# The last rows of T at the end of the first factorisation: copies from PSUM in rounds in place of a transfer

**Profiler page.** One profiled execution on the slowest core, in us unless ns is written; L12 is line 12 of the kernel. 1 busy time (PEld: TensorE's weight loads), 2 busy tenths in 40 slices (PEclk: granted clock), 3 DMA queues, 4 the chain that ended last, 5 costly groups with the idle time before them and its releaser, 6 DMA issues.

```text
span 1040.4 us, 28820 instructions
## 1 busy us (share of the span) xinstructions
PE 920.8 (89%) x11675; PEld 709.2 (68%) x11675; DVE 788.5 (76%) x2870; ACT 545.6 (52%) x1098; POOL 304.1 (29%) x256
## 2 busy tenths in 40 slices
PE   4799999999999697689898848767899999999998
PEld 1467777777786576577796646656677777777766
DVE  6778788787769999988598989694666666666663
ACT  5578788787855443223344321202555655665673
POOL 4354535445421000000000000004764464464340
PEclk9899999999999898879999868888999999999999
DMA  5344556647327553244600000583433344243131
GB/s 160 75 102 123 130 145 186 156 96 157 98 102 233 174 134 94 64 126 112 173 23 3 5 3 5 153 194 86 103 91 102 72 112 102 72 112 93 41 81 62
DMA packets 170648, 108.03 MB, mean 104 GB/s; under 512 B 79152, under 2 KB 163504, under 8 KB 169904
## 3 DMA queue, kind: packets, MB, share of 16 engines
q1 hardware_dynamic: 153616, 89.35, 34.1%
q10 hardware_dynamic: 16896, 16.78, 5.2%
HBM read 44.96 MB, written 37.75 MB: 79 GB/s over the span
## 4 chain that ended last, share of the span: by engine, by line
PE 35%; DVE 12%; issue 2%; POOL 1%; DMA 1%; ACT 0%; SPq 0%; POOLq 0%; DVEq 0%
PE ldl_work L2129 11%; PE ldl_work L2117 10%; DVE lane_matrix L1180 3%; DVE ldl_rank_one L1173 3%; PE ldl_work L2099 2%; PE ldl_work L1421 1%; PE ldl_work L2090 1%; PE ldl_work L2083 1%; PE ldl_work L2082 1%; PE ldl_work L1695 1%; PE ldl_work L2069 1%; PE ldl_work L1444 1%; DVE ldl_odd_row L1162 1%; DVE lane_rows L1206 1%; DVE ldl_lane_dinv L1167 1%
## 5 line engine op out<-in xcount | busy, mean ns | idle before, releaser
L447 DVE TENSOR_TENSOR ffn_h_rest<-ffn_ps_h,ffn_h_high 128x512 f16<-128x512 f32 x128 | 86.4, 685 | 55.2 <-ACT ffn_ps_h L632 54.7
L1879 POOL TENSOR_TENSOR T<-T,out_bv_rows 128x512 f32<-128x512 f32 x16 | 20.3, 1270 | 365.3 <-DMA out_bv_rows<-in_bqkv 365.3
L631 ACT ACTIVATE ffn_h_high<-ffn_ps_h,b_columns 128x512 f16<-128x512 f32 x128 | 87.9, 687 | 64.7 <-PE ffn_ps_h L713 64.2
L727 PE MATMUL ffn_ps_y<-w_ternary,ffn_h_high 128*128 128x256 f16 x512 | 118.5, 274 | 0.0
L727 PE MATMUL ffn_ps_y<-w_ternary,ffn_h_rest 128*128 128x256 f16 x512 | 118.4, 273 | 0.0
L2129 PE MATMUL ldl_work<-w_ternary,ldl_panels 128*128 128x256 f16 x512 | 118.2, 273 | 0.0
L713 PE MATMUL ffn_ps_h<-ffn_xT_high,w_ternary 128*128 128x512 f16 x256 | 98.5, 385 | 10.3 <-DVE ffn_h_rest L447 10.2
L713 PE MATMUL ffn_ps_h<-ffn_xT_rest,w_ternary 128*128 128x512 f16 x256 | 98.3, 384 | 0.0
L2117 PE MATMUL ldl_work<-out_xT_high,w_ternary 128*128 128x512 f16 x256 | 97.0, 379 | 0.0
L2117 PE MATMUL ldl_work<-out_xT_rest,w_ternary 128*128 128x512 f16 x256 | 97.0, 379 | 0.0
L632 ACT ACTIVATE ffn_ps_h<-ffn_ps_h,b_columns 128x512 f32<-128x512 f32 x128 | 84.1, 657 | 0.0
(11 more groups left out here) (222 smaller groups left out, 2350.4 us busy)
## 6 DMA issues: line engine op xcount, KB each, us to landing
ffn_x<-in_x SPq DMA_DIRECT2D x16, 512.0 KB, 4.4
x_scratch<-ffn_x_out ACTq DMA_DIRECT2D x16, 512.0 KB, 3.3
aT_scratch<-ffn_aT SPq DMA_DIRECT2D x16, 512.0 KB, 5.2
inv_aT<-aT_scratch SPq DMA_DIRECT2D x16, 512.0 KB, 5.2
T<-x_scratch SPq DMA_DIRECT2D x16, 512.0 KB, 3.8
uT_scratch<-ffn_uT SPq DMA_DIRECT2D x16, 256.0 KB, 5.1
inv_uT<-uT_scratch SPq DMA_DIRECT2D x16, 256.0 KB, 4.3
qT_scratch<-inv_qT SPq DMA_DIRECT2D x16, 256.0 KB, 3.8
```

Source lines behind the costliest of these rows:

```text
L447: nc.vector.tensor_tensor(hl[n % 2][:, f], ps_h[f % 3][:], hh[n % 2][:, f], ALU.subtract).then_inc(hl_done, 1)
L631: nc.scalar.activation(hh[n % 2][:, f], ps_h[f % 3][:], ACT.Gelu, bias=c.b1[:, f:f + 1])
L727: ins = nc.tensor.matmul(ps_y[t % 2][:], part[n % 2][:, f, t * P:(t + 1) * P], c.w2[:, f], start=(f == 0 and part is hh), stop=(f == FC - ...
```

**Timings so far.**

- median of 3 runs: 1039.09 us
- lowest and highest: 1037.74 and 1043.4 us
- the profiled execution's own time: 1042.48 us
- its span in the profile: 1040.4 us
- its mean granted TensorE clock: 0.944
- busy: TensorE, VectorE, ScalarE: 920.8, 788.5, 545.6 us

**Reference program.**

```python
def _L0_attn_ref(x, Wq, bq, Wk, bk, Wv, bv, Wo, bo):
    ...
    def step(carry, qkv):
        A, M = carry
        q, k, v = qkv
        s_t = jnp.sum(k * q, axis=-1, keepdims=True)
        u = k / (jnp.linalg.norm(k, axis=-1, keepdims=True) + EPS)
        Au = jnp.einsum('bij,bj->bi', A, u)
        denom = 1.0 + jnp.sum(u * Au, axis=-1, keepdims=True)
        A = A - jnp.einsum('bi,bj->bij', Au, Au) / denom[..., None]
        z = Au / denom
        alpha = s_t * z
        M = M + jnp.einsum('bi,bj->bij', v, alpha)
        o = jnp.einsum('bij,bj->bi', M, q)
        return ((A, M), o)
...
x = x + 0.5 * _L0_ffn_ref(_layernorm(x, axis=-1), W1, b1, W2, b2)
x = x + _L0_attn_ref(_layernorm(x, axis=-1), ...)
x = x + 0.5 * _L0_ffn_ref(_layernorm(x, axis=-1), W1, b1, W2, b2)
```

**Patch.** In the first factorisation the last block row of T no longer goes through `Y[NW - 1]` and four transfers. TensorE signals after each of the four rounds of its last products. ScalarE and VectorE copy each quarter's part of a bank (32 partitions x 512 floats) straight from PSUM to partitions 96 to 127 of T: of the 16 parts ScalarE takes 2, 2, 3 and 3 in the four rounds, and VectorE 2, 2, 1 and 1. SyncE stores no last rows, and its last wait counts four transfers fewer.

```diff
--- before.py
+++ after.py
@@ -941,7 +941,7 @@
     nd_done = sem("minus_dinv_done")
     stored = sem("stored")
     e.rows_in = [stored] * 4 if first else [sem(f"last_rows_in{q}") for q in range(4)]
-    e.stored, e.all_stored = stored, 16 * (8 * NW if first else 8 * (NW - 1) + 4)
+    e.stored, e.all_stored = stored, 16 * (8 * (NW - 1) + 4)
     if not first:
         W_read = sem("right_sides_read")
         e.last_d_done = last_d_done = sem("last_dinv_done")
@@ -1023,6 +1023,12 @@
         if (r, what) in fill_number:
             eng.wait_ge(emptied, fill_number[r, what] + 1)
 
+    def last_rows(copy, phase, q):
+
+        b = (phase + q) % 4
+        return copy(m.T[block_of(NW - 1), NQ * q + 4 * b:NQ * q + 4 * b + 4],
+                    area(NW, "done")[rows_of(q), 4 * b:4 * b + 4])
+
     def inject_units(i, r, start):
 
         for b, q in bank_order():
@@ -1111,7 +1117,7 @@
                 keep_d(r - 1)
                 if first and r < NW:
                     load_u(sp, r)
-            if first and r:
+            if first and 0 < r < NW:
                 keep_rows(r - 1)
             if not first and r == NW - 1:
                 fetch_q()
@@ -1248,11 +1254,10 @@
                     pr = slice(4 * b, 4 * b + 4)
                     nc.vector.tensor_copy(YR[NW - 1][:, pr], area(NW, what)[:, pr]).then_inc(half_emptied, 1)
                 return
-            v.wait_ge(filled, fill_number[NW, what] + 1)
-            for b in (2, 3):
-                pr = slice(4 * b, 4 * b + 4)
-                i = nc.vector.tensor_copy(Y[NW - 1][:, pr], area(NW, what)[:, pr])
-            i.then_inc(half_emptied, 1)
+            for phase in range(4):
+                v.wait_ge(filled, fill_number[NW, what] + phase + 1)
+                for q in ((2, 3) if phase < 2 else (3,)):
+                    last_rows(nc.vector.tensor_copy, phase, q)
 
         def last_d():
 
@@ -1319,8 +1324,15 @@
                     pr = slice(4 * b, 4 * b + 4)
                     copy(m.W[block_of(NW - 1), pr], work[rows_of(0), pr]).then_inc(emptied, 1)
                 return
+            if r == NW:
+                for phase in range(4):
+                    act.wait_ge(filled, fill_number[r, what] + phase + 1)
+                    for q in ((0, 1) if phase < 2 else (0, 1, 2)):
+                        i = last_rows(copy, phase, q)
+                i.then_inc(emptied, 1)
+                return
             act.wait_ge(filled, fill_number[r, what] + 1)
-            for b in range(2 if r == NW else 4):
+            for b in range(4):
                 pr = slice(4 * b, 4 * b + 4)
                 if what == "done":
                     k = r - 1
@@ -1420,9 +1432,9 @@
             for n, (p, q) in enumerate(tile_order()):
                 i = nc.tensor.matmul(work[rows_of(q), p, cols], T_of[(r - 1) % 2][rows_of(q), :, p], src[rows_of(q), p, cols],
                                      start=True, stop=True)
-                if not first and r == NW and n % NQ == NQ - 1:
+                if r == NW and n % NQ == NQ - 1:
                     i.then_inc(filled, 1)
-            if first or r < NW:
+            if r < NW:
                 i.then_inc(filled, 1)
 
         def inject(work, r, src, cols, dst, alone):
```

**After the run.** New time over old: 0.9958, so close to no change.

| | before | after |
|---|---|---|
| median | 1040.07 us (11 runs) | 1036.38 us (11 runs) |
| lowest and highest | 1035.24 and 1043.4 us | 1031.71 and 1039.34 us |
| ratio to before, 95% interval | | 0.9958 (0.9943 to 0.9973) |
| span in the profile, mean granted clock | 1040.4 us, 0.944 | 1035.2 us, 0.944 |

The ratio, times 1040.07 us, is 4.4 us less, between 2.8 and 5.9 us; the two medians lie 3.7 us apart.

The account below looks back on a forecast made before the run. The prediction took the seam between the factorisations, where every later instruction waits for T's last transfer, as the bound: 1039.1 - 2.8 = 1036.3 us, range 1033.2 to 1039.2 us, with the possible clock saving left out of the sum.

Parts of the forecast that it names:

- That SyncE's last wait ends the first block before the change, and ScalarE's copy of the dot products (u_dot_q) ends it after: Seam between factorisations: SyncE's 3.7 us wait to 499.1 us ends the block before; u_dot_q's copy at 496.27 us after.
- That the seam shrinks by 2.8 us: Between the factorisations: with 0.5 us of barrier, the second one's first transfer is issued at 496.8 us instead of 499.6.
- That the copies fit beside the products and the dot products: First factorisation's end: ScalarE's ten copies end at about 494.7 us, VectorE's six at 494 us, both before 495.4 us.
- That the shorter idleness would save up to 1 us of low clock, or only move it: Second factorisation's start: TensorE's granted clock is 0.57 in 500 to 504 us; shorter idleness saves up to 1 us or moves it.
- That the dot products end when they did: Before the seam: TensorE ends the dot products at 495.38 us, and the change leaves them alone.
- The way to a slower kernel: PSUM reads beside TensorE's writes slow both, delay dot products over 2.8 us, and the clock dip covers more: 1041 us; slower 0.03.

**Why the prediction held in its direction and its time, and what it sized too small.**

**The main cause.** The kernel got faster because the barrier between the two factorisations no longer waits for the transfer of T's last rows. With transfers of that size issued some 75 us earlier and no copies in rounds (they carry other rows, so T's last rows hold wrong values), the kernel took 1036.99 us, ratio 0.9954, as the change itself did on the same chip (1036.89 us, 0.9955). With the change's copies kept and four transfers of the same size put back behind them, it took 1041.56 us, ratio 1.0006. The measured gain is 4.4 us (2.8 to 5.9 us).

**The time.** Forecast were 1036.3 us, 2.8 us less than a median of 1039.1 us; measured were 1036.38 us. That the two meet is partly luck: the median of before over 11 runs was 1040.07 us, 1.0 us above the base of the forecast, and the gain was larger than forecast, 3.7 us by the medians and 4.4 us by the ratio. The two misses cancel.

**That SyncE's last wait ends the first block before the change, and ScalarE's copy of the dot products (u_dot_q) ends it after.** This held. SyncE waited 3.7 us for T's transfer before and 1.1 us for the small transfers of the inverted diagonal blocks (dinv) after. The block then ended with ScalarE's copy of u_dot_q, at 496.91 us, 0.27 us ahead of the next block's first transfer, and SyncE now waited for the others, 6.3 us.

**That the seam shrinks by 2.8 us.** Slightly small. Leaving out the length of the 128 last products, the way from their release (VectorE's last transpose of dinv) to the next block's first transfer fell from 8.79 to 5.73 us, by 3.06 us. The forecast put 0.5 us of barrier behind u_dot_q; the trace shows 0.27 us.

**That the copies fit beside the products and the dot products.** This held: ScalarE's ended at 494.63 us and VectorE's at 493.29 us, forecast for 494.7 and 494 us, ahead of the dot products' end at 496.02 us. That ScalarE's time agrees to the tenth is chance, as the products began 0.85 us earlier than in the profile of before and took 1.49 us longer. The margin of ScalarE's copies was 1.39 us where 0.7 us was forecast, and 1.10 us in a profile with the products at full clock (the change with four transfers put back); a copy took ScalarE 0.60 us, not the 0.65 us of the forecast. The rounds matter for this step: with all copies held back to the fourth round, ScalarE's ended 1.5 us after the dot products, and the way from the products' end to u_dot_q's end grew from 5.40 to 6.92 us.

**That the shorter idleness would save up to 1 us of low clock, or only move it.** This is the term that was sized too small, and it was left out of the sum. The row that it went by, a granted clock of 0.57 over 4 us, would have allowed an estimate of 4 x (1 - 0.57) = 1.7 us. In the profiles in which the barrier waits for a transfer (three of them, 3.6 us of TensorE idleness and more), the granted clock is 0.50 to 0.57 at the start of the second block, and VectorE's first copy comes 5.17, 5.82 and 6.13 us after the block's first transfer. In the four without that wait (0.56 us of idleness) the clock there is 1.00 and the copy comes 3.98 to 4.16 us after. Before against the change, two profiles each, that is 5.50 us against 3.98 us: 1.5 us more, besides the 3.06 us, together 4.6 us. The measured 4.4 us lies near that, but its interval, 2.8 to 5.9 us, holds 3.06 us alone as well, and the rest of the second block scatters over 3.2 us between the seven profiles. That the 1.5 us reaches the end of the kernel is likely and not shown. The Trainium skill (TensorE: Matmul & The Clock Gate, HAM oscillation — how this bites in real kernels) describes this: a wait for a transfer lets the clock fall to half rate, and the work behind it starts slow. By it the traces agree, 0.57 behind the wait and 1.00 without.

**That the dot products end when they did.** In the profile of the change this missed: the products ahead of them took 5.21 us in place of 3.72 us, since the clock was low there (0.57), which took back 1.5 us in that execution. The forecast named the shift of the low clock only for the stretch behind the seam. Copies beside the products aren't the reason: with the transfers put back the same copies ran beside them and the products took 3.72 us at full clock, while with the transfer early and no copies until their end they took 5.39 us at low clock.

**The way to a slower kernel** was that reads of a PSUM bank slow TensorE's writes to its other rows. It did not come: the 128 products took 3.72 us with copies beside them (the change with four transfers put back) and 3.72 us without (copies only after the fourth round), both at a granted clock of 1.00. The Trainium skill (PSUM — Partial Sum Buffer, PSUM bank collisions raise a hardware error ⚠️) states that two engines may access one bank at once if they keep to different quadrants of 32 partitions; the traces agree, as the products in the kernel with the transfers put back took no longer for it.

**What stays open.** The low clock over the last products showed in three of the four profiles without the wait and in none of the three with it. One of the four had 3.72 us there, and the work ahead is the same (but for the early transfer in one kernel), so it need not belong to the change; TensorE's idleness before the products was 0.43, 1.44, 1.68 and 2.38 us where they were fast and 1.96, 2.50 and 4.34 us where they were slow, which doesn't sort them cleanly. Were they slow in every execution of the change, 1.5 to 2.4 us of the 4.6 us would be lost, and 2.2 to 3.1 us be left, about the low end of the interval. How often it happens was not measured, so how the 4.4 us divides between the shorter barrier and the clock stays open as well.

**What to carry to other kernels.**

Where a barrier ends a stage, list what each engine and queue still has to finish and when; a transfer that only moves 32 rows to other partitions can cost the whole barrier several microseconds (here 3.06 us), while engines that are idle there can copy the same rows straight from PSUM as each round of products ends. Price the clock too: behind the idleness at the seam the same work started slow, here by 1.5 us within the first 6 us, of which single profiles can't show how much is left at the end. The round-wise start of the copies was needed to keep them off the path, for 1.5 us. And a forecast that meets the measured time is not thereby right in its terms: compare the gain, and not only the time.

**What the runs showed of the hardware.**

- ScalarE and VectorE read finished quarters (32 partitions) of PSUM banks while TensorE wrote the next rounds to other quarters of them, with no loss on TensorE: 128 products in 3.72 us at a granted clock of 1.00, with and without copies beside them.
- The same 128 products took 5.21, 5.39 and 6.09 us where the granted clock over most of them was 0.57, 0.63 and 0.50.
- A copy of 32 partitions x 512 floats from PSUM to other partitions took ScalarE 0.6 us (5.96 us for ten) and VectorE 0.67 us (4.04 us for six).
- The length of TensorE's last idle stretch alone doesn't tell the clock behind it: after 2.38 us it was full, in another kernel's profile after 1.96 us low.
